# First attention's ends: turned scores of the last units in two pairs of banks, last rows one tile at a time, first values ahead of the first scores, third batch's rows turned later

**Profiler page.** One profiled execution on the slowest core, in us unless ns is written; L12 is line 12 of the kernel. 1 busy time (PEld: TensorE's weight loads), 2 busy tenths in 40 slices (PEclk: granted clock), 3 DMA queues, 4 the chain that ended last, 5 costly groups with the idle time before them and its releaser, 6 DMA issues. The chain is left out here.

```text
span 1679.6 us, 32723 instructions
## 1 busy us (share of the span) xinstructions
PE 1456.9 (87%) x11594; PEld 1280.7 (76%) x11594; DVE 972.7 (58%) x2432; ACT 639.1 (38%) x1414; POOL 421.9 (25%) x655
## 2 busy tenths in 40 slices
PE   4899985699958999999996899999999978875765
PEld 3577754689957888888885799999999966654554
DVE  4787754222216666666665655555555547767996
ACT  1344431122115445444542344444444412234553
POOL 2011111233213444343322021100000046730222
PEclk8899998799979999999998999999999988996898
DMA  6774600981410000010000454224436221100000
GB/s 145 121 121 87 105 9 19 324 286 62 137 41 14 8 16 12 20 36 14 8 8 14 163 176 175 98 102 177 175 121 231 88 70 52 31 7 1 14 12 26
DMA packets 97294, 139.83 MB, mean 83 GB/s; under 512 B 10080, under 2 KB 81248, under 8 KB 97056
## 3 DMA queue, kind: packets, MB, share of 16 engines
q1 hardware_dynamic: 79792, 109.83, 22.4%
q0 software_dynamic: 6368, 18.62, 3.9%
q10 hardware_dynamic: 11024, 9.97, 1.9%
HBM read 111.12 MB, written 14.42 MB: 75 GB/s over the span
## 5 line engine op out<-in xcount | busy, mean ns | idle before, releaser
L1882 PE MATMUL f_ph<-f_xgT,f_w 128*128 128x128 f32 x2496 | 286.9, 276 | 2.4 <-ACT f_xgT L1916 2.4
L1882 PEld LDWEIGHTS f_ph<-f_xgT,f_w 128*128 128x128 f32 x2496 | 283.8, 193 | 2.9 <-ACT f_xgT L1916 1.7
L1041 ACT ACTIVATE a_work<-a_ps,a_bias 128x128 f32<-128x128 f32 (+1 forms) x256 | 104.3, 419 | 172.1 <-issue 87.0
L1963 DVE TENSOR_TENSOR f_w_low<-f_w,f_w_high 128x2048 fp32r<-128x2048 f32 x39 | 89.4, 2292 | 99.9 <-ACT f_w_high L1922 99.8
L1241 POOL TENSOR_TENSOR a_work<-a_work,a_recip 128x256 f32<-128x256 f32 (+1 forms) x128 | 103.3, 828 | 147.5 <-DVE a_recip L1160 146.4
L1853 POOL DMA_INDIRECT f_xg<-normed_x,order x38 | 36.0, 948 | 333.2 <-PE f_px L1871 324.8
L584 DVE CUSTOM_DVE_ANT_0 a_shut_s<-a_ps,a_neg 128x256 f32<-128x256 f32 x256 | 93.0, 419 | 28.5 <-PE a_ps L255 28.0
L1922 ACT ACTIVATE f_w_high<-f_w 128x2048 fp32r<-128x2048 f32 x39 | 74.5, 1910 | 85.6 <-DVE f_yg L1975 85.6
L1165 DVE TENSOR_TENSOR a_qk<-a_ps,a_qk 128x512 fp32r<-128x512 f32 x64 | 44.2, 691 | 96.9 <-ACT a_qk L1058 96.9
L496 ACT ACTIVATE a_pT<-a_ps 128x1024 f32<-128x1024 f32 x64 | 65.6, 1025 | 88.5 <-PE a_ps L255 88.5
L1684 PEld LDWEIGHTS f_ph<-f_xgT,f_w 128*128 128x128 f32 x736 | 87.7, 196 | 6.0 <-DMA f_w<-in_f_w 3.0
(11 more groups left out here) (342 smaller groups left out, 3461.6 us busy)
## 6 DMA issues: line engine op xcount, KB each, us to landing
f_w<-in_f_w SPq DMA_DIRECT2D x70, 1024.0 KB, 7.4
sorted_y<-f_yg ACTq DMA_DIRECT2D x62, 128.0 KB, 1.7
a_qs<-a_part SPq DMA_DIRECT2D x48, 128.0 KB, 4.3
a_ks<-a_part SPq DMA_DIRECT2D x42, 128.0 KB, 6.2
normed_x<-a_xn SPq DMA_DIRECT2D x16, 256.0 KB, 2.2
x<-in_x SPq DMA_DIRECT2D x8, 256.0 KB, 6.2
a_mask<-in_mask SPq DMA_DIRECT2D x8, 256.0 KB, 2.9
a_maskT<-in_maskT SPq DMA_DIRECT2D x8, 256.0 KB, 3.5
```

The costliest lines, as they stand in the source:

```text
L1041: act.activation(prob[:, s, i, t * P:(P if t == 0 else TRI)], ps[:, SB + 2 * s + i, t * S:(t * S + P * (t + 1))], ACT.Exp, bias=bias[:, s, ...
L1882: mm = pe.matmul(ph[:, q, n, f * P:(f + 1) * P], w[:, s, k, (q * FQ + f) * P:(q * FQ + f + 1) * P], xgT[:, s, k, :], start=(k == 0), stop= ...
L1963: dve.tensor_tensor(w2_parts[1][:, s, :, :], w2[:, s, :, :], w2_parts[0][:, s, :, :], ALU.subtract).then_inc(w2_low, 1)
```

**Starting point.**

| | us |
|---|---|
| median of 3 runs | 1681.46 (1673.26 to 1688.16) |
| the profiled execution: time / span | 1681.45 / 1679.6 |
| start of the first exponential of the first attention | 57.3 |
| its last logits | 283.45 |
| TensorE busy from 57 to 90 us | 29.61 of 33.00, granted clock 1.00 |
| TensorE busy from 0 to 57 us | 28.11, granted clock 0.76 |
| TensorE busy from 238 to 264 us | 21.92 of 26.00, granted clock 0.93 |

**Reference program.**

```python
def _L0_xattn_ref(q, k, v, Wq, bq, Wk, bk, Wv, bv, Wo, bo, mask):   # H = 16, dk = 16
    qh = (q @ Wq.T + bq).reshape(B, S, H, dk).transpose(0, 2, 1, 3)
    kh = (k @ Wk.T + bk).reshape(B, S, H, dk).transpose(0, 2, 1, 3)
    vh = (v @ Wv.T + bv).reshape(B, S, H, dk).transpose(0, 2, 1, 3)
    scores = jnp.einsum('bhqd,bhkd->bhqk', qh, kh) / jnp.sqrt(jnp.float32(dk))
    scores = jnp.where(mask[:, None, :, :] == 0, jnp.float32(NEG), scores)
    attn = jax.nn.softmax(scores, axis=-1)
    ctx = jnp.einsum('bhqk,bhkd->bhqd', attn, vh)
    return ctx.transpose(0, 2, 1, 3).reshape(B, S, D) @ Wo.T + bo

x = x + _L0_xattn_ref(_layernorm(x), ctx_1024, ctx_1024, ..., mask)
x = x + _L0_ffn_ref(_layernorm(x), ...)     # a router's top expert of 8
x = x + _L1_xattn_ref(...)
x = x + _L1_ffn_ref(...)
x = x + _L2_xattn_ref(...)
x = x + _L2_ffn_ref(...)
x = x + _L3_xattn_ref(...)
x = x + _L3_ffn_ref(...)
```

**Change tried.** Four things change, all in the first attention. Turned scores of units 55 to 63 alternate between the banks `SC` and `ST`, and TensorE waits before such a unit for the exponentials of the unit before the last one instead of the last one. The output product of the last batch has a bank for each half of the rows, and its residual and statistics are done one half at a time. The values of the first batch are projected at step (`i` = -2, `u` = 1), behind the first queries, instead of at (`i` = -2, `u` = 7), behind the first scores. The third batch's normalised rows are turned at `u` = 5 of `i` = -1 instead of `u` = 2.

```diff
--- before.py
+++ after.py
@@ -122,6 +122,14 @@
         def bank(m):
 
             return ST if m < AHEAD and m % 2 else SC
+
+        def turned_bank(k):
+
+            return SC if k + AHEAD >= B * U and k % 2 else ST
+
+        def out_bank(b, t):
+
+            return MB + (t if b == B - 1 else 0)
 
         def to_stack(engine, w, n, b):
 
@@ -264,11 +272,14 @@
                 if is_unit(k):
                     if k % U == 0:
                         pe.wait_ge(neg_ready, k // U + 1)
-                    if k >= 1:
+                    if k + AHEAD >= B * U:
+                        pe.wait_ge(max_done, B * U)
+                        pe.wait_ge(exp_done, k - 1)
+                    elif k >= 1:
                         pe.wait_ge(exp_done, k)
                     if k == 0:
                         pe.wait_ge(consts_made, 2)
-                    shut(ST, negT, k // U)
+                    shut(turned_bank(k), negT, k // U)
                 if is_unit(m):
                     if m >= AHEAD:
                         pe.wait_ge(max_done, m)
@@ -281,7 +292,7 @@
                 if is_unit(k):
                     if k % U == 0:
                         pe.wait_ge(mrow_landed, (k // U + 1) * 64)
-                    pairs(ST, ks, qs, ROWS + 2, k // U, k % U, False).then_inc(st_ready, 1)
+                    pairs(turned_bank(k), ks, qs, ROWS + 2, k // U, k % U, False).then_inc(st_ready, 1)
 
             def turn_maxima(b):
                 pe.wait_ge(max_done, b * U + U)
@@ -348,10 +359,9 @@
                 if t == 0:
                     pe.wait_ge(norm_done, b * 2 + 2)
                 for n in range(NG):
-                    mm = pe.matmul(ps[:, MB, t * S:(t + 1) * S], onorm[:, n, t * P:(t + 1) * P], wo[:, n, :],
+                    mm = pe.matmul(ps[:, out_bank(b, t), t * S:(t + 1) * S], onorm[:, n, t * P:(t + 1) * P], wo[:, n, :],
                                    start=(n == 0), stop=(n == NG - 1))
-                if t == TB - 1:
-                    mm.then_inc(wo_ready, 1)
+                mm.then_inc(wo_ready, 1)
 
             def turn_rows(b, xn, normed, done):
 
@@ -387,7 +397,7 @@
                     turn_sums(i - 1)
                 if u == 1 and (i == -3 or i >= -1 and is_batch(i + 2)):
                     keys(max(i + 2, 0))
-                if u == (2 if i < 0 else 3) and is_batch(i + 3):
+                if u == (2 if i < -1 else 5 if i < 0 else 3) and is_batch(i + 3):
                     if i == -3:
                         pe.wait_ge(ident_in, 16)
                     if i >= 1:
@@ -413,7 +423,7 @@
                     route(i - 2)
                 if u == 6 and is_batch(i + 1):
                     turn_maxima(i + 1)
-                if u == 7 and is_batch(i + 2):
+                if u == (1 if i == -2 else 7) and is_batch(i + 2):
                     values(i + 2)
                 if u == 7 and is_batch(i):
                     weigh(i, NG - 1)
@@ -494,7 +504,7 @@
                 if k >= 4:
                     act.wait_ge(pv_done, k // 2 - 1)
                 act.activation(pT[:, u // 2 % 2, 2 * (u % 2):2 * (u % 2) + 2, :, :].rearrange("p j t n -> p j (t n)"),
-                               ps[:, ST:ST + 2, :], ACT.Exp, scale=float(D0) ** -0.5).then_inc(exp_done, 1)
+                               ps[:, turned_bank(k):turned_bank(k) + 2, :], ACT.Exp, scale=float(D0) ** -0.5).then_inc(exp_done, 1)
 
             def split_maxima(b):
                 act.wait_ge(mt_ready, b + 1)
@@ -611,16 +621,31 @@
                 for c in range(2):
                     dve.wait_ge(l_ready, b * 2 + c + 1)
                     if b >= 1:
-                        dve.wait_ge(wo_ready, b)
+                        dve.wait_ge(wo_ready, TB * b)
                     dve.tensor_tensor(onorm[:, 2 * c:2 * c + 2, :].rearrange("p a n -> p (a n)"),
                                       oraw[:, 2 * c:2 * c + 2, :].rearrange("p a n -> p (a n)"), ps[:, MB + c, :],
                                       ALU.mult).then_inc(norm_done, 1)
 
             def residual(b):
-                dve.wait_ge(wo_ready, b + 1)
+                dve.wait_ge(wo_ready, TB * (b + 1))
                 xs = x[:, b * TB:(b + 1) * TB, :]
                 dve.tensor_tensor(xs, ps[:, MB, :].rearrange("p (t d) -> p t d", t=TB), xs, ALU.add
                                   ).then_inc(resid_done, 1)
+
+            def last_rows():
+                b = B - 1
+                for t in range(TB):
+                    dve.wait_ge(wo_ready, TB * b + t + 1)
+                    dve.tensor_tensor(x[:, b * TB + t, :], ps[:, out_bank(b, t), t * S:(t + 1) * S], x[:, b * TB + t, :], ALU.add
+                                      ).then_inc(resid_done, 1)
+                    dve.wait_ge(resid_done, b + t + 1)
+                    dve.bn_stats(st1[:, t, :], x[:, b * TB + t, :]).then_inc(parts_done, 1)
+                count[0] += TB
+                dve.wait_ge(parts_done, count[0])
+                dve.wait_ge(root1, b)
+                for t in range(TB):
+                    ins = dve.bn_aggr(mv1[:, t, :], st1[:, t, :])
+                ins.then_inc(stats1, 1)
 
             for k in steps:
                 i, u = k // U, k % U
@@ -663,9 +688,11 @@
                     normalise(i - 1)
                 if u == 4 and is_batch(i):
                     take_out(i, 0)
-                if u == 5 and is_batch(i - 1):
+                if u == 5 and is_batch(i - 1) and i < B:
                     residual(i - 1)
-                if u == 6 and is_batch(i - 1):
+                if u == 5 and i == B:
+                    last_rows()
+                if u == 6 and is_batch(i - 1) and i < B:
                     dve.wait_ge(resid_done, i)
                     statistics(i - 1, st1, mv1, root1, stats1)
                 if u == 6 and is_batch(i + 1):
```

**Predicted.** Between its ends the first attention was taken as bound by TensorE's fixed order. Start 3.4 - 1.5 + 0.5 = 2.4 us, plus 3.3 and 0.6 at the end, sum 6.3 us: 1675.2 us, 80% range 1667 to 1684.

**After the run.** New time over old: 0.996, so close to no change.

The changed kernel takes 1674.31 us (median of 20 runs, 1669.04 to 1680.32) where the kernel before took 1681.23 us (20 runs, 1673.26 to 1688.69). The ratio is 0.996, 95% interval 0.9945 to 0.9974: faster by 6.9 us, with 4.4 to 9.2 us inside the interval.

The account below looks back on a forecast made before the run.

Parts of the forecast that it names:

- largest term: End of the first attention: two pairs of banks for turned scores remove TensorE's waits for exponentials, about 3.3 us.
- The values: Start of first attention: first values move to where TensorE idles; second unit and second batch's queries start about 3.4 us earlier.
- pay-back: Start: second batch's queries, without the values in front, may meet the lower clock and lose about 1.5 us.
- The third rows turned later: Start: removes TensorE's 3.83 us wait for VectorE, but VectorE's maxima set the pace; worth 0.5 us.
- The banks: End: 3.4 us wait before mask products goes nearly whole, 1.3 us before a last weighing partly; about 3.3 us.
- The wait of 1.3 us before the last weighing: End: TensorE's wait before a last weighing, expected to go partly with two pairs of banks.
- The last rows: Last batch: half of residual and statistics (0.69 + 0.75 us) moves under the output product's second half; 0.6 us.
- That the gain passes whole to the end: First attention: a gain at either end should pass whole to the unchanged stages behind it.

**Why the prediction was right in sum and wrong in its largest term.**

**The outcome.** The change was forecast to take 6.3 us off, to 1675.2 us; it took 6.9 us off (interval 4.4 to 9.2), to 1674.31. The main cause is the first batch's values, which left the way from the first scores to the first exponential: that way took 28.00, 28.61 and 27.21 us in three executions with the old order of the start, and 25.35 and 26.32 us in two in which the values alone of the start were moved, 2.1 us less in the mean, though single pairs of these differ by 0.9 to 3.3 us; with the third rows turned later as well it took 25.19 us. Second is the second pair of banks, 1.9 us. Third are the last rows by halves, 0.6 us. Together that is 2.1 + 1.9 + 0.6 = 4.6 us, or 5.3 us with the 27.94 - 25.19 = 2.75 us of the one execution with the full start; both lie inside the interval and below its middle. About 0.3 us of it was given back later in that execution. That the forecast came within 0.6 us of the median is therefore in part luck: it had the banks 1.4 us too high, and the pieces that the stretches show add up to less than it.

**The values, forecast at 3.4 us less 1.5 us of pay-back: right.** All of the 2.1 us was gained between the first scores and the turning of the first maxima: 20.97, 22.38 and 20.98 us in the old order, 19.12 and 19.43 us with the values moved. From there to the exponential it took 6.2 to 7.0 us in either order. The values took 3.49 to 3.78 us in their old place in four executions. In the new one the second batch's queries took 3.11 to 3.78 us in three executions, where they had taken 1.99 to 2.37 us behind the values. The granted clock from 29.3 to 34 us after the change was 0.61, so most of it the lower of the two levels of TensorE's clock (1.2 and 2.4 GHz), after the engine had done little between 21 and 29 us. Near the start the time that products took is the surer sign, as the recorded clock can be wrong there: in the kernel with only the two pairs of banks it stands at 1.00 where the eight products of the values took 3.78 us, longer than the 3.49 us that the same products took before at a recorded 0.60:

```profile
29.30:34.00 4.70, 4.70 (x14) 3.29 (x16) 1.73 (x9) 0.00 (x0) 0.00 (x0) 1.00 0.27 93
```

When TensorE was given extra products between 16 and 27 us, the same queries took 2.00 us and the first exponential came 0.9 us sooner after the first scores. The page "TensorE: Matmul & The Clock Gate" of the Trainium skill, in its Part 1, says that the throttled state is the default and that activity releases it; the trace agrees, 2.00 against 3.20 us for the same eight products.

**The third rows turned later, forecast at 0.5 us: not settled.** It did remove TensorE's wait of 3.83 us for VectorE, and VectorE's maxima ended about 0.6 us earlier in the pair of traces: the turned maxima went from 50.28 to 47.47 us, 2.81 us, where the step ahead of it (the third batch's rows normalised, 42.04 to 39.81 us) had gained 2.23 us. But then the second batch's first scores waited 0.58 us for the transfer of the keys. Alone it gave a start of 27.42 us, which lies among those of the old order, and taken out of the full change it gave 26.32 instead of 25.19 us, with 0.58 us of that in queries that met a lower clock. Up to the turning of the first maxima the full change took 18.17 us, against 19.12 and 19.43 us in the two kernels with the values moved and the rows turned early, so a gain there is likely; how much of it is left at the exponential is not shown.

**The banks, forecast at 3.3 us: this step failed, and the traces of before and after alone would have hidden it.** They show 21.59 and 18.39 us, 3.2 us apart. But two more executions with one pair of banks took 20.27 and 20.29 us, at a granted clock of 1.00 instead of 0.92, and all four kernels with two pairs took 18.37 to 18.39 us. So the banks are worth 1.9 us; the other 1.3 us were a stretch of lower clock in the one execution that was profiled before. The forecast took the 3.4 us that weight loads waited for exponentials as time to be won. Those waits overlap the tail of products still running: TensorE's own idle time in the stretch was only 21.59 - 19.06 = 2.53 us, and 1.27 us of idle time remained after. At equal clock idle time fell from 20.27 - 17.60 = 2.67 us to 18.38 - 17.12 = 1.26 us, which is 1.4 of the 1.9 us; the other 0.5 us went from the recorded time of the products themselves, 17.60 to 17.12 us. The wait of 1.3 us before the last weighing, of which the forecast took a part, stayed whole: the last weighing needs the very last exponential, however many banks there are.

**The last rows, forecast at 0.6 us: right.** From the last weighing to the first step of the reciprocal root it took 12.23 us before and 11.63 to 11.64 us in all four executions with the halves, all at clock 1.00. The halves need two banks because TensorE writes the second half while VectorE reads the first. "PSUM — Partial Sum Buffer" of the Trainium skill, in its section on bank collisions, says that two engines must not use one bank in the same partitions at the same time; no run here shows a collision.

**That the gain passes whole to the end: right within what can be seen.** From the first instruction of the gates to the end it took 1395.66 us before and 1394.95 us after, and between 1391.89 and 1398.60 us in six other kernels that do not differ there. A loss or a gain of a microsecond behind the change would not show in single executions.

**What stays open.** Whether one pair of banks makes the lower clock likelier (it was seen in one of three executions with it and in none of four with two pairs; a fourth with one pair had its waits filled with extra products and stayed at 1.00), and what makes up the difference between the pieces, 4.6 to 5.3 us, and the median's 6.9 us, which the interval does not require to be explained. Stretches at the lower clock may be part of it. From the last weighing to the root three more executions without the halves took 13.00, 13.27 and 14.00 us, at clocks of 0.87, 0.87 and 0.76, and none of the four with them did. If that is more than chance, the mean of the four without is 1.5 us above the 11.64 us with them, 0.9 us more than the halves are worth at equal clock. The products slow down there before the output product, so the halves themselves are not seen to cause it. A wait of about 0.35 us for the maxima's rows before the fourth batch's first exponential appeared in two of three executions with the later turning and in none of five without; its cause wasn't found.

**What to carry to other kernels.**

When a gain of a few microseconds is read from one trace before and one after, compare TensorE's busy time and its granted clock in the stretch as well as its length: the same products busy for 19.06 and 17.12 us mean that part of the difference is the clock. An unchanged stretch of other kernels' traces is the cheapest control. For a wait that is to be removed, take the idle time of the matrix products as a first estimate and not the waits of the weight loads (2.53 us against 3.4 us here, and 1.9 us won), and ask which of the waits is for the last producer itself, as no buffer removes that one. Work moved out of a busy place into an idle one can leave its successor at the lower clock; here 0.9 us was paid back so, about a third of what the move would otherwise have given.

**What the runs showed of the hardware that was not expected.**

The same program ran the same code in visibly different times. The first scores of the first batch came between 26.3 and 29.3 us after the start in eight executions, although the code ahead of them differs only in where and how often the values are computed; the first products, behind the same loads, began at 8.84 us in one and at 6.12 us in another. The stretch from the last weighing to the root, unchanged in four kernels, took 12.23, 13.00, 13.27 and 14.00 us, the 13.00 and 14.00 us with a granted clock of 0.87 and 0.76 where the shortest had 1.00.

The same eight products over 128 columns of the spread sums, with the same idle time of 1.61 us ahead of them, took 1.97 us in the kernel with the banks alone and 1.09 us in the kernel before:

```profile
267.53 1.97 PE L347 MATMUL a_ps<-ident,a_wide 128*128 128x128 f32 x8 [1.61 <-POOL a_wide L438]
```

```profile
269.40 1.09 PE L340 MATMUL a_ps<-ident,a_wide 128*128 128x128 f32 x8 [1.61 <-POOL a_wide L431]
```

So with gaps of 1 to 2 us between short groups of products the level of the clock is a matter of how the execution happens to lie. The same Part 1 says that the point where the clock changes varies from run to run, because the monitor runs freely and does not start anew with the kernel; the traces agree on the variation, with clocks of 0.76, 0.87 and 1.00 over identical code; its cause no run here shows.
